# Weight and key sends moved between two queues, with the engines' order tables remade

## What was changed

SyncE sends the weight units from the fourth on; ScalarE sends the tokens of batch 0 and then the first three units. The keys of the first attention's second half are stacked by SyncE. All five strings of order are new.

```diff
     "tensor": (
-        "uububbuubbuububbssstssuttsbsubtausatabatbtubsstasauatsssabtatutsautaatstuasastasstsuatusatstsatuauat"
...
+        "ububbubbubbubusbssbutsstbsbsatatusbsattuabaststuasattsaustatassatatuutsasatusustatssautuastasuautatu"
...
     "scalar": (
-        "uuwwnuwtwuuwbuwnwbkuwuuwwubwtweueuwhehuhweuwuekbhueehuhwwbwheuuweuhweuwhebhehuheehwehuwhweuwuehehueh"
...
+        "unutuuuubunbkbtuuuebehehebeheheuhhubeuhueuhehueehuuhheehuehuueehueheuhuheuuuehuheeheheehhhenehthttebe"
...
     "sync": (
-        "xmmkkkkxcxmckkwmkxkcmckkkkckkckckkkkkckckkkkkssss"
+        "xumuumuukucuuukuuukuuuukuuuuumuuuuxxukcxmkwkckmckkkkckkckkkkckkckksckkkksss"
     ),
...
+            def load_unit(n):
+
+                if n >= STAGES:
+                    sp.wait_ge(*low_made(UNITS[n - STAGES]))
+                    if UNITS[n - STAGES] in SP_OF:
+                        sp.wait_ge(sem("start_product"), SP_OF[UNITS[n - STAGES]] + 1)
+                sp.dma_start(in_stage(n)[:, :, :], weights[n].rearrange("p (a b) -> p a b", a=KC)).then_inc(
+                    sem(f"w_loaded{n % STAGES}"), 16)
...
-                    if g:
+                    if g or c:
                         sp.dma_start(KS[r][at, :, :], parts[c][:, pk, 1, :]).then_inc(sem(f"stack{r}"), 16)
...
             sp.dma_start(smalls[:, :], small).then_inc(sem("small_loaded"), 16)
-            load_x(0)
...
+                "u": (load_unit, [(n,) for n in range(AHEAD, len(UNITS))]),
...
+            act.dma_start(X[0][:, :, :], x_v[0]).then_inc(sem("x_loaded0"), 16)
             for n in range(AHEAD):
-                load_unit(n)
...
+                load_first(n)
...
-                                "u": (split_high, units), "k": (stack_keys, [(0, 0), (0, 1)]), "b": (piece, pieces_of("scalar", "b")),
...
+                                "u": (split_high, units), "k": (stack_keys, [(0, 0)]), "b": (piece, pieces_of("scalar", "b")),
```

More of the change, by code:

```diff
@@ new lines @@
+        "sstastsaatsftabtfsaabsbffffttbbsaatbbtafatffaassffsstftffftfsffaafsttffssfaaftsfbatstfbsbfafffstaabs"
+        "btsatfbtsbafaafstbffsttasfafsfftastbffstfftsasfbtbtbfaffaafsfbsbtfafstfftsbabsataatbtfsbsaatfftabssf"
+        "tasftsfffaftatfsfsffstaaffbasftffttsafabastsftffsatafsttbasbtabfasbsaatsfftstfafstfffsfastftasffatfa"
+        "tsbtfasaffaafsftftbasbstafsftfsfstbtsabastbfsbattsafssftatfatsafatfsatafstfsfftsaffasbtfassatfftbast"
+        "basfstfatftbstasbfaafstbbatbasttasasbstsaatsbbtftsaabtbaatstsfafstaatbssabtstssbatatstaatssatabbtasa"
@@ L122 @@
+        "tsbfbtasfsftsatbsatasbtstaastsaatbstsatatasbstastasatsbatbsatsatfsbtsaatsbfstastfttasbbaassatbfttasa"
+        "sftftassaffstfstaafftatsafsftafsatsftbstfasafabtsfbstfftasbfbtsafatfbsbsttaasabtatsastbsatatsbastbas"
+        "aftstbbastsfftsabbststsaafatatffaasttfsfafftsfafsstatffasataffsttfsafstasftsatafsaftstsfaftstaastats"
+        "fsataastfftaatffaafffffzfffzzffffzffffffffffffffff"
     ),
     "scalar": (
-        "uuwwnuwtwuuwbuwnwbkuwuuwwubwtweueuwhehuhweuwuekbhueehuhwwbwheuuweuhweuwhebhehuheehwehuwhweuwuehehueh"
@@ L125 @@
[L125 to L129, removed]
@@ L130 @@
-        "ehgehfhegheehehehtehheeehhnhethhefghfgtfgfgntfgfgfgfg"
+        "unutuuuubunbkbtuuuebehehebeheheuhhubeuhueuhehueehuuhheehuehuuehueheuhuheuuuehuheeheheehhhenehthttebe"
+        "uehehbenhbhthfgeefheghnfgehefghheehettthhbeeheebhnhtnhbeefhgtehefehgnehfhgheefhgebehthttbheeheehbehh"
+        "nhetnbehfegheefthghehfghefegheehthethebhheehehebnhhetbehefhgehfgehnefhgheehefhgtheehthtebheheeehebhn"
+        "hetbhheefhegheehfheghehefngheethfhegheehbhehethebehhebhnethehethehenbhtehehebhheehheebehhethehehehhe"
@@ L131 @@
+        "behhnetbehehehehebhheehehehtehehtehehheheebhheethhebehheehehbnehetthheehfhgeeefhhgeehhnefehghehteefh"
+        "gehebhehtebhhebehhethenhehtehehehbethehebheehebenhhtehhefgehhfeghefheheghefheghehehehetehheehhenheht"
+        "eehhefhghfgftgfgntfgfgfgfg"
     ),
     "vector": (
-        "gnnyuyutuyubyybyybummytymmlumyllumbmluymlsbylylmmmuumluslymblylmlmulmsyllmymmulmslmlyumlmylylysmlmun"
-        "lmlmmtttsmbllfmnllbnmtlsbmlmlmlmlmsmtlmlmllmsflmttmlmblfnmmslnbltlmmlbmlmsnlmmlltblmmblsmmlbftllttms"
@@ L135 @@
[L135 to L139, removed]
+        "nguntyuyuubybybytymymumbymmllbmmllmllsmubymlumlmlymuslymlmylumlsuluymmlyyulmmlumsylymulmyluyyslmmlmy"
@@ new lines @@
+        "lnmmllmsltlttmbfmnlmbslnlbltlmmmlsmlmlmllmsfmlmtttmmbllfmnlnsblmtlmlbsnmlmtmlmblmblmmllsmlmbftllttmm"
+        "lbslmfmnlbmlnslltmmblmmlsmtmllmmlsllmmlftlmtslmmlblmlmfnlnbsmllmtmmllsbmmllmmmlllmsllmtsfmltltmblmml"
+        "mfmnnlblmslmtmmllbmmlslmlmlsmmllmmllsmtlmmllblmmlfmtsmlblfnnbmllsmtmllmmtsmllmbltmllsmlmlbflmmsmlmbl"
+        "mlmlmlsltmmlnlbslmlmtmblmfmllmslmbmllmmlsmllmtlmlmslmtlmlmlsmmblmlmtmllbmsllfmnlnmbmsllmtmlmllmmtlms"
+        "llmlmsmlmlmlmltsmmllmbfllmtmbslflmnbmllmlsmtmlltmlmslmlbmmltlmbmlfmnlmsmblltmsllmlmmllsmlmlmslmlmmll"
@@ L140 @@
+        "mmlsfmltmllmfnmlsmllmlmtsmllllstznftfffff"
     ),
     "gpsimd": (
-        "nnpubukuuububpuurouboukbuobounuropbunronbkfboffofrobnkonbrfnfobfrfobnonrkfrfobfofbobnnobfrrfobofofbo"
-        "onnrbfbforfrfobonboborobnoobbonoboorboboobrnnbrofobfoffboonbrborobonboofrbfoffonofooffnfrr"
+        "nnpukkbbuubuubrbuuobouupuouuonoukobnbubnofrfrfprofkrobnonfnbfbforofbonrnobkrfoffbforbonobrfnfboffrob"
+        "noonbrbfofroffboobnnboroboobbronobbobooobrnnobbrfooffofbonboboobnoroffbobforrfonofoofffnrr"
@@ L625, in _, with load_first @@
         def _(act):
[L626 to L631, removed]
+            def load_first(n):
                 act.dma_start(in_stage(n)[:, :, :], weights[n].rearrange("p (a b) -> p a b", a=KC)).then_inc(
@@ L751, in hidden_high @@
                 act.activation(hh[n % 2][:, :, :], hidden(name, k, b)[:, :, :], ACT.Copy).then_inc(sem("h_high"), 1)
+            act.dma_start(X[0][:, :, :], x_v[0]).then_inc(sem("x_loaded0"), 16)
             for n in range(AHEAD):
-                load_unit(n)
-            in_order("scalar", {"h": (high, heads), "e": (exps, heads), "w": (load_unit, [(n,) for n in range(AHEAD, len(UNITS))]),
-                                "u": (split_high, units), "k": (stack_keys, [(0, 0), (0, 1)]), "b": (piece, pieces_of("scalar", "b")),
+                load_first(n)
+            in_order("scalar", {"h": (high, heads), "e": (exps, heads),
+                                "u": (split_high, units), "k": (stack_keys, [(0, 0)]), "b": (piece, pieces_of("scalar", "b")),
                                 "t": (piece, pieces_of("scalar", "t")), "n": (piece, pieces_of("scalar", "n")), "f": (hidden_sum, HIDDEN), "g": (hidden_high, HIDDEN)})
```

## The program it belongs to

```python
# layer 0
tgt = tgt + self_attn(layer_norm(tgt), mask)          # score/4 + mask, softmax
tgt = tgt + (memory @ Wg.T + bg)
tgt = tgt + relu(layer_norm(tgt) @ W1.T + b1) @ W2.T + b2
# layer 1
tgt = tgt + block_sparse_self_attn(layer_norm(tgt))   # causal; a router, from batch 0, keeps blocks of 64
tgt = tgt + mha_cross(layer_norm(tgt), memory)
tgt = tgt + ff(layer_norm(tgt))
```

## Where the time went without the edit

| | |
|---|---|
| time of the profiled execution | 506.9 us |
| span of the slowest core (all: 498.3 to 505.1) | 505.1 us |
| TensorE matmul busy | 456.3 us (90%) |
| VectorE busy | 400.8 us (79%) |
| ScalarE busy | 406.2 us (80%) |
| GpSimd busy | 216.9 us (43%) |
| chain that ended last: TensorE, VectorE, ScalarE | 45%, 22%, 8% |
| chain that ended last: issuing by SyncE, by ScalarE | 8%, 1% |
| chain that ended last: DMA | 5% |

### One profiled run, no edit

One profiled execution on the slowest core, in us unless ns is written; L12 is line 12 of the kernel. 1 busy time (PEld: TensorE's weight loads), 2 busy tenths in 40 slices (PEclk: granted clock), 3 DMA queues, 4 the chain that ended last, 5 costly groups with the idle time before them and its releaser, 6 DMA issues.

```text
span 505.1 us, 13444 instructions; the slowest of 8 cores (498.3 to 505.1 us)
## 1 busy us (share of the span) xinstructions
PE 456.3 (90%) x4610; PEld 414.4 (82%) x4610; DVE 400.8 (79%) x1264; ACT 406.2 (80%) x934; POOL 216.9 (43%) x308
## 2 busy tenths in 40 slices
PE   3989889799999999999999988898889999998987
PEld 3867878588988998989988977787769978897886
DVE  3417688986898897698797799999997899889522
ACT  3337788888889668889989889999999898997743
POOL 2544443276366317635427454333264352441350
PEclk9999876999999799999999999999999999999899
DMA  6464654232211311031211324231332113121000
GB/s 190 105 142 100 133 107 134 77 107 59 58 45 43 105 38 49 3 85 42 66 42 47 81 59 96 70 83 34 86 84 60 28 43 81 49 63 44 2 22 22
DMA packets 55720, 35.14 MB, mean 70 GB/s; under 512 B 5986, under 2 KB 51939, under 8 KB 55652
## 3 DMA queue, kind: packets, MB, share of 16 engines
q1 hardware_dynamic: 49748, 25.88, 20.1%
q10 hardware_dynamic: 5904, 8.39, 6.8%
HBM read 12.75 MB, written 1.05 MB: 27 GB/s over the span
## 4 chain that ended last, share of the span: by engine, by line
PE 45%; DVE 22%; SPq 8%; ACT 8%; issue 8%; DMA 5%; POOL 3%; ACTq 1%; DVEq 0%; PEldq 0%; POOLq 0%
PE PT L1058 9%; PE T L1016 8%; PE T L1018 7%; PE T L1017 7%; DVE PL L837 6%; DVE PR L818 5%; PE SC L1047 4%; SPq L504 4%; SPq L506 4%; PE AV L1075 3%; ACT PR L674 3%; DMA KS<-parts 3%; PE T L1095 2%; DVE rest L886 2%; DVE nmax L812 2%
## 5 line engine op out<-in xcount | busy, mean ns | idle before, releaser
L837 DVE TENSOR_TENSOR PL<-PT,PH 128x512 f16<-128x512 f32 (+1 forms) x208 | 132.2, 643 | 21.9 <-ACT PH L661 21.5
L1058 PE MATMUL PT<-ident,PR 128*128 128x128 f32 x768 | 127.6, 290 | 10.1 <-DVE PL L837 5.9
L661 ACT ACTIVATE PH<-PT 128x512 f16<-128x512 f32 (+1 forms) x208 | 116.0, 565 | 20.3 <-PE PT L1058 13.4
L674 ACT ACTIVATE PR<-PR,nmax 128x256 f32<-128x256 f32 (+1 forms) x288 | 120.1, 479 | 7.0 <-DVE nmax L818 6.4
L1058 PEld LDWEIGHTS PT<-ident,PR 128*128 128x128 f32 x768 | 91.2, 149 | 20.2 <-issue 9.6
L1047 PE MATMUL SC<-KS,QS 96*128 96x256 bf16 (+1 forms) x416 | 77.8, 277 | 7.3 <-DMA KS<-parts 3.2
L1016 PE MATMUL T<-XH,WH 128*128 128x256 f32 x232 | 73.9, 319 | 3.8 <-DVE rest L878 2.5
L1075 PE MATMUL AV<-V,PH 128*128 128x49 bf16 x768 | 66.0, 187 | 6.9 <-DVE PL L837 4.1
L818 DVE CUSTOM_DVE_ANT_0 PR<-SC,mask_add 128x256 f32<-128x256 f32 x160 | 60.3, 419 | 13.1 <-PE SC L1047 7.5
L1017 PE MATMUL T<-XL,WH 128*128 128x256 f32 x232 | 67.0, 289 | 0.0
L1018 PE MATMUL T<-XH,WL 128*128 128x256 f32 x232 | 66.9, 288 | 0.0
(11 more groups left out here) (137 smaller groups left out, 1085.8 us busy)
## 6 DMA issues: line engine op xcount, KB each, us to landing
QS<-parts SPq DMA_DIRECT2D x156, 64.0 KB, 2.8
KS<-parts SPq DMA_DIRECT2D x144, 64.0 KB, 2.7
X<-weights ACTq DMA_DIRECT2D x17, 256.0 KB, 3.7
ctx_tok<-ctx_in SPq DMA_DIRECT2D x9, 256.0 KB, 3.4
spare<-weights ACTq DMA_DIRECT2D x6, 256.0 KB, 3.1
hf<-weights ACTq DMA_DIRECT2D x6, 256.0 KB, 3.4
X<-x SPq DMA_DIRECT2D x5, 256.0 KB, 4.3
mask_add<-mask SPq DMA_DIRECT2D x5, 256.0 KB, 4.6
```

Of the source, the lines that this page charges most:

```text
L661: act.activation(PH[j % RING_T][:, blocks(a), :], PT[j % 2][:, blocks(a), :], ACT.Copy).then_inc(sem("p_high"), 1)
L674: ins = act.activation(probs, scored, ACT.Exp, bias=nmax[:, j % RING_P, qt:qt + 1], scale=-1.0)
L837: dve.tensor_tensor(PL[j % RING_T][:, at, :], PT[j % 2][:, at, :], PH[j % RING_T][:, at, :], ALU.subtract).then_inc(sem("p_low"), 1)
L1058: ins = pe.transpose(PT[j % 2][:, block_of(kc, qt), :], PR[:, j % RING_P, qt, kc * P:(kc + 1) * P], ident[:, :])
```

## A guess before measuring

TensorE was taken as the bound behind the start, 456.3 us busy of 505.1. Terms of 4.2 and 2.36 us summed to 6.6, of which about 5.9 was taken from 506.9, giving 501.0 us, range 494.0 to 508.5.

## Measured

Change in run time: +2.5%.

The changed kernel took 519.52 us (median of four runs) against 505.29 us before. Two of the four runs, 518.88 and 537.91 us, had one half of the chip at a lower clock and longer; the ratio goes by the fast ones, 517.26 and 520.16 us: 1.0246 times the time, interval 1.0191 to 1.0300. It is slower by 2.5%; that it is slower is clear, that it is so by a full 2% not quite.

What follows compares the result with a forecast made beforehand.

Steps and rivals of the forecast that it cites:

- the remade tables behind the start: In the remaining 400 us, the new order tables could give or take a few microseconds; not in the sum.
- Taking two start products from ahead of the first scores: In TensorE's order at the start, six products instead of eight precede the first scores, saving some 4.2 us.
- sending the first tokens ahead of the weights: At the start, sending the tokens first may bring the first scores some tenths of a microsecond earlier.
- the forecast sum's 6.6 us: At the start, 4.2 us from start products plus 2.36 us from key sends; five to six us expected to survive.
- The send term: Just behind the first scores, SyncE issuing the second half's key sends frees ScalarE's datapath of 2.36 us idle.
- The way to a slower kernel: In SyncE's in-order sends, a waiting weight send delays one more stack by about 10 us: about 517 us; slower chance 0.14.

## Looking back

### Why the prediction was wrong

The forecast was 501.0 us with a range of 494.0 to 508.5 us; the kernel takes 519.52 us.

**The main cause is the remade order behind 200 us, where no send changed its queue.** With the kernel before up to the fifth attention and only the changed order behind it, the time was 517.61 us against 506.83 us, 2.1% where the whole change measured 2.5%. (The start and the rest, measured apart, cost 0.8% and 2.1%, which the intervals allow to add up to 2.5%.) On core 2 that rest took 308.3 us instead of 299.9 us at the same granted clock, with 7.3 us of the 8.4 us in TensorE's waits. Over the 8 cores the time from the fifth attention on grew by 9.5 us in the mean (300.1 to 309.6 us) and TensorE's waits behind 200 us by 7.6 us (21.8 to 29.4 us). The lower clock level held 4.1 us longer there (6.8 against 2.7 us); half of that, about 2 us, is an estimate of what it cost. The prediction named this term, the remade tables behind the start ("give or take a few microseconds"), and left it out of the sum. That step failed: it should have had a price and a range of its own, since all five strings were new for 13 attentions.

**What the waits are.** TensorE's turns wait longer for VectorE's low halves (9.3 us instead of 4.8 us on core 2), and scores wait for ScalarE's exponentials (2.9 us there). About half of the loss came when only the fifth to eighth attentions had the new order (511.42 us against 505.66 us, 1.0%), so it is spread and not one slip. With TensorE's string edited at five of the waits the scores' wait fell from 3.3 to 0.6 us in the mean, the turns' wait rose from 9.6 to 11.1 us, and the time did not fall (520.29 us). So TensorE's string, at these places, is not the cause by itself; that it lies in the strings together is likely and not shown. Which other string sets the pace stays open, as the strings were not exchanged one at a time.

**The earlier first scores came near the forecast, by chance in part, and their worth was wrong.** Taking two start products from ahead of the first scores was said to bring them some 4 us earlier, and sending the first tokens ahead of the weights some tenths; in the mean they came 4.9 us earlier (30.9 us instead of 35.8 us). But with the changed strings and the old sends they came 2.3 us earlier (33.5 us), and with the moved sends and the old strings no earlier (35.9 us). So the two were worth more together than either alone, and the first tokens landed at 4.3 us instead of 7.5 us, far more than some tenths earlier. That five to six of the forecast sum's 6.6 us would survive was a second step that failed: the third attention began at 116.1 us instead of 114.5 us. With the whole changed start and the old order behind it the kernel took 509.82 us, 0.8% more than before. In the trace, the tokens of the batch that the third attention needs wait 15.6 us for the last start product (2.3 us before) and leave at 93.61 us, as late as ever (92.52 us); the mean of the cores is 89.7 us (89.0 before). All 19 start products are needed before those tokens, and the last of them came no earlier.

**Where the lead went meanwhile.** In the changed kernel's core 1 SyncE sends in order, and between 43.24 and 52.09 us it made twelve stack sends; the weight unit behind them left at 52.13 us, and ScalarE waited 3.16 us for it. Another unit left at 62.07 us, when GpSimd had freed its stage, took 7.79 us to land, and ScalarE waited 2.83 us for it. TensorE waited 3.72 us behind that second unit; its earlier wait of 2.49 us was for VectorE and ended before the first of these units had landed. Within 0.3 us of the end of each of these two waits the granted clock fell to 0.50, the lower of its levels (1.2 of 2.4 GHz), and stood there from 55 to 64 and from 73 to 98 us. The mean over the cores' stretches of 75 to 100 us was 0.65, where it was 0.87 before. The Trainium skill ("TensorE: Matmul & The Clock Gate", "HAM oscillation — how this bites in real kernels") tells of such falls when TensorE waits for a transfer. The trace agrees in the second fall, after 3.72 us behind a late unit; the 2.49 us ahead of the first were a wait for VectorE. Up to 200 us the lower level held 40.1 us in the mean (32.4 before), so by an estimate, half of the difference, the clock explains at most 4 of the 10 us. Another part of the lead was work put off: at 73 us 4.6 of the 19 start products were still to be made in the mean, 3.8 before. That the lead was lost by this chain is read from one core's trace and not shown by a run: none with the changed order brought these units earlier.

**The send term.** A third step failed here. The prediction gave 2.36 us to freeing ScalarE of the second half's key sends. With the sends alone moved and the old strings the kernel took 509.68 us, 0.8% longer, so nothing of this gain was left. On one core twelve stack sends stood in SyncE's line ahead of a weight unit, which left at 51.45 us where ScalarE had sent it at 43.16 us, and TensorE stood still for 4.41 us until 54.50 us; all 8 cores show this wait, of 2.48 to 5.27 us. ScalarE gained nothing either: the gap of 2.36 us was gone, but it waited 3.62 us for the same unit, and in the mean of the cores its idle time from 40 to 66 us grew from 5.2 to 8.8 us. The Trainium skill ("DMA: Bandwidth & Descriptors", "Issuing engines are not separate DMA queues") says that issuing from several engines at once saves only the issuing time. The trace agrees that this is what was given up, for twelve sends in one line took 8.3 us (33.33 to 41.63 us in the changed kernel).

**The way to a slower kernel** was named with the queue's order, as one late stack with about 517 us. That the time is near it is chance, as it came by another road: weights behind stacks rather than stacks behind weights, no net gain at the start, and the loss behind 200 us.

### What to carry to other kernels

An order that is remade everywhere for a change in one place must be priced everywhere: keep the old order behind the point where the change ends, and the new part can be measured by itself. An earlier start is worth only what the next gate lets through, so look for what the following stage waits for (here the last start product) before counting the gain. A wait read in one engine's order is no proof that moving steps in that order will end it.

### What the runs showed of the hardware

The granted clock depended on the order of the steps. In the stretch from 75 to 100 us its mean over the cores was 0.87 before and 0.89 with the sends alone, but 0.65 with the change, 0.69 with its start and the old order behind, and 0.55 with the changed strings and the old sends.

Behind 200 us, the time at the lower level, summed from the trace's clock records of one execution each, was 2.7 us in the mean before, 6.0 us with the change, 6.8 us with the changed order behind 200 us alone, and 12.9 us when five places of that order were mended. That edit left TensorE's waits at 30.3 us in place of 29.4 us, and the cores ended 4.0 us later in the mean (514.3 against 510.3 us). By an estimate, half of the 6.1 us more at the lower level, the clock makes about 3 us of this. The two times, 520.29 and 517.61 us, have overlapping intervals, so that the edit made the kernel slower is not shown.

Weight units that left close together landed later. On the core shown of the changed kernel, five left SyncE between 62.07 and 67.43 us and took 5.07 to 8.03 us to land; on the core shown of the kernel before, no unit that left after 10 us took more than 5.23 us.
